# Setup of a fused attention and experts block: statistics, stack transfers and weight transposes moved, and waits removed

## The diff under test

Three things are done. In the setup, the statistics of batch 0 are worked out alone first and normalised with them; those of the other batches follow on VectorE, and their inverse roots are taken on GpSimd (`roots_of_all`) after the splits of batch 0. The stacks of batch 0 are sent part by part as GpSimd finishes each part, and the first store of parameters comes behind them. The loads of the experts' weights go from SyncE's queue to ScalarE's, after the second modulation, and their ten groups of transposes go from ahead of the first score to half steps 20 to 29 of `batch(-1)`, with ScalarE's copies. In the experts' loop, waits that other waits imply are removed: two a tile on each of TensorE, ScalarE and VectorE.

```diff
@@ -101,6 +101,7 @@
 MAP_BURST = 3
+ROOT_STEPS = 4
...
@@ -340,6 +341,8 @@
         prm_ready = sem("prm_ready")
+        x_stats_done = sem("x_stats_done")
+        root_step = sem("root_step")
...
@@ -408,6 +411,7 @@
         N_SETUP = SETUP_FFN + len(FFN_GROUPS)
+        FFN_AT = 2 * NG * GROUP - AHEAD_STEPS + 4
...
@@ -469,13 +473,6 @@
             load_const(place[:, :], place_c, more_loaded)
-            sp.dma_start(ffn_nat[:, 0, :].rearrange("p (k d) -> p k d", d=D),
-                         wg.rearrange("e i d -> (e i) d").rearrange("(k p) d -> p k d", p=P)).then_inc(ffn_loaded, 16)
-            sp.dma_start(ffn_nat[:, 1, :].rearrange("p (k d) -> p k d", d=D),
-                         wu.rearrange("e i d -> (e i) d").rearrange("(k p) d -> p k d", p=P)).then_inc(ffn_loaded, 16)
-            sp.dma_start(ffn_nat[:, 2, :].rearrange("p (e i) -> p e i", e=NE),
-                         wd.rearrange("e d i -> d e i")).then_inc(ffn_loaded, 16)
...
@@ -523,9 +520,16 @@
                         sp.wait_ge(st_ready, STEPS * (NB - 2))
+                if d is None and n == 0:
+                    for made, part in enumerate((2, 1) if i else (0, 1)):
+                        sp.wait_ge(pool_step, 3 * i + made + 1)
+                        for u in range(STACK_DMAS):
+                            if PART_OF[i][u] == part:
+                                sp.dma_start(st[0][u:P:SIDE // DK, :, :], parts[:, part, :]).then_inc(stacked[i], 16)
...
                 for u, part in enumerate(PART_OF[i]):
-                    sp.dma_start(st[n % 2][u:P:SIDE // DK, :, :], parts[:, part, :]).then_inc(stacked[i], 16)
+                    if d is not None or n or part == (0 if i else 2):
+                        sp.dma_start(st[n % 2][u:P:SIDE // DK, :, :], parts[:, part, :]).then_inc(stacked[i], 16)
...
@@ -566,6 +570,10 @@
                 if b == -1:
+                    sp.wait_ge(prm_ready, 3)
+                    sp.wait_ge(root_step, ROOT_STEPS)
+                    store_prm(slice(0, EARLY))
+                    sp.wait_ge(prm_stored, 16)
...
@@ -580,11 +588,8 @@
                     stack_shift(b + 1, 0, d)
-            sp.wait_ge(prm_ready, 2)
-            store_prm(slice(0, EARLY))
-            sp.wait_ge(prm_stored, 16)
             batch(-1)
-            sp.wait_ge(prm_ready, 3)
+            sp.wait_ge(prm_ready, 4)
...
@@ -730,16 +735,20 @@
-            def ffn_weights():
+            def second_modulation():
...
                 pe.matmul(bank[0:NB, 0:3 * D], c_t[:, :], wmod_s[:, 3 * D:6 * D], start=True, stop=True).then_inc(setup_filled, 1)
-                pe.wait_ge(ffn_loaded, 48)
-                for i, (w, c0, n, width) in enumerate(FFN_GROUPS):
-                    bank = setup_bank(SETUP_FFN + i)
-                    for m in range(n):
-                        mm = pe.transpose(bank[0:width, P * m:P * (m + 1)],
-                                          ffn_nat[:, w, width * (c0 + m):width * (c0 + m + 1)], ident[:, :])
-                    mm.then_inc(setup_filled, 1)
...
+            def turn_ffn_weights(i):
+                w, c0, n, width = FFN_GROUPS[i]
+                if i == 0:
+                    pe.wait_ge(ffn_loaded, 48)
+                if i >= 2:
+                    pe.wait_ge(setup_drained, SETUP_FFN + i - 1)
+                for m in range(n):
+                    mm = pe.transpose(ps[0:width, EXP_BANK + i % 2, P * m:P * (m + 1)],
+                                      ffn_nat[:, w, width * (c0 + m):width * (c0 + m + 1)], ident[:, :])
+                mm.then_inc(setup_filled, 1)
...
@@ -838,6 +847,8 @@
                             weigh_values(b, g, hh, d)
+                        if b == -1 and 0 <= step - FFN_AT < len(FFN_GROUPS):
+                            turn_ffn_weights(step - FFN_AT)
...
@@ -869,11 +880,13 @@
-            ffn_weights()
-            pe.wait_ge(setup_drained, N_SETUP)
+            second_modulation()
+            pe.wait_ge(setup_drained, SETUP_MOD2 + 1)
...
             pe.wait_ge(more_loaded, 16 * N_MORE)
-            for b in range(-1, FIRST):
+            batch(-1)
+            pe.wait_ge(setup_drained, N_SETUP)
+            for b in range(FIRST):
...
@@ -891,7 +904,6 @@
                 along(pe, x_loaded[m % SLOTS], lambda q: 16 * ((PAIR * q + m) // SLOTS + 1), q, d)
-                along(pe, xt_taken, lambda q: PAIR * q + m, q, d)
...
@@ -911,7 +923,8 @@
             def down(m, q, d, e):
-                along(pe, hidt_taken, lambda q: PAIR * q + m + 1, q, d)
+                if PAIR * q + m == NTILE - 1:
+                    pe.wait_ge(hidt_taken, NTILE)
...
@@ -988,21 +1001,6 @@
             act.copy(c_t[:, :], bank[:, NE:NE + NB]).then_inc(setup_drained, 1)
-            act.wait_ge(setup_filled, SETUP_MOD + 1)
-            act.copy(mod[:, :, :].rearrange("p a b -> p (a b)"), ps[:, SETUP_MOD % 2, 0:3 * NB]).then_inc(setup_drained, 1)
...
-            def ffn_weights():
-                act.wait_ge(setup_filled, SETUP_MOD2 + 1)
-                act.copy(mod_r[:, :, :].rearrange("p a d -> p (a d)"), ps[0:NB, SETUP_MOD2 % 2, 0:3 * D]).then_inc(setup_drained, 1)
-                for i, (w, c0, n, width) in enumerate(FFN_GROUPS):
-                    act.wait_ge(setup_filled, SETUP_FFN + i + 1)
-                    act.copy((wd_t if w == 2 else wgu_t[:, w, :, :])[:, c0:c0 + n, :].rearrange("p k d -> p (k d)"),
-                             ps[0:width, (SETUP_FFN + i) % 2, 0:P * n]).then_inc(setup_drained, 1)
...
-            def prm_of(n):
...
-                return prm_a if n else prm[:, 0, :]
...
@@ -1010,6 +1008,32 @@
+            normalise_first()
+            act.wait_ge(setup_filled, SETUP_MOD + 1)
+            act.copy(mod[:, :, :].rearrange("p a b -> p (a b)"), ps[:, SETUP_MOD % 2, 0:3 * NB]).then_inc(setup_drained, 1)
...
+            def second_modulation():
+                act.wait_ge(setup_filled, SETUP_MOD2 + 1)
+                act.copy(mod_r[:, :, :].rearrange("p a d -> p (a d)"), ps[0:NB, SETUP_MOD2 % 2, 0:3 * D]).then_inc(setup_drained, 1)
...
+            def load_ffn_weights():
+                act.dma_start(ffn_nat[:, 0, :].rearrange("p (k d) -> p k d", d=D),
+                             wg.rearrange("e i d -> (e i) d").rearrange("(k p) d -> p k d", p=P)).then_inc(ffn_loaded, 16)
+                act.dma_start(ffn_nat[:, 1, :].rearrange("p (k d) -> p k d", d=D),
+                             wu.rearrange("e i d -> (e i) d").rearrange("(k p) d -> p k d", p=P)).then_inc(ffn_loaded, 16)
+                act.dma_start(ffn_nat[:, 2, :].rearrange("p (e i) -> p e i", e=NE),
+                             wd.rearrange("e d i -> d e i")).then_inc(ffn_loaded, 16)
...
+            def drain_ffn_weights(i):
+                w, c0, n, width = FFN_GROUPS[i]
+                act.wait_ge(setup_filled, SETUP_FFN + i + 1)
+                act.copy((wd_t if w == 2 else wgu_t[:, w, :, :])[:, c0:c0 + n, :].rearrange("p k d -> p (k d)"),
+                         ps[0:width, EXP_BANK + i % 2, 0:P * n]).then_inc(setup_drained, 1)
...
+            def prm_of(n):
...
+                return prm_a if n else prm[:, 0, :]
...
@@ -1060,6 +1084,8 @@
                                                ps[:, bank_of(EXP_BANK, side, step), :], ACT.Exp, scale=SCALE).then_inc(exps_done, 1)
+                        if b == -1 and 0 <= step - FFN_AT < len(FFN_GROUPS):
+                            drain_ffn_weights(step - FFN_AT)
...
@@ -1075,11 +1101,12 @@
-            normalise_first()
+            act.wait_ge(prm_ready, 2)
...
             misc_drain("k", 0, None)
-            ffn_weights()
+            second_modulation()
+            load_ffn_weights()
...
@@ -1096,11 +1123,9 @@
                         along(act, xt_ready, lambda q: PAIR * q + m + 2, q, d)
-                        along(act, gu_ready, lambda q: PAIR * q + m, q, d)
...
                         along(act, gu_ready, lambda q: PAIR * q + m + 1, q, d)
-                        along(act, hid_ready, lambda q: PAIR * q + m - 1, q, d)
...
@@ -1141,24 +1166,25 @@
             settled(dve.memset(before[:, :], 0.0))
-            def moments(quarters):
...
-                for q in quarters:
-                    dve.wait_ge(x_all_loaded[q], 16)
-                    for t in range(NT // 4 * q, NT // 4 * (q + 1)):
+            def x_stats(batches):
...
+                for b in batches:
+                    if b % EARLY == 0:
+                        dve.wait_ge(x_all_loaded[b // EARLY], 16)
+                    for t in range(QT * b, QT * (b + 1)):
                         ins = dve.bn_stats(st6[:, t, :], x_all[:, t, :])
-                    settled(ins)
-                    for t in range(NT // 4 * q, NT // 4 * (q + 1)):
-                        ins = dve.bn_aggr(mv[:, t, :], st6[:, t, :])
                 settled(ins)
-                tiles = slice(NT // 4 * quarters[0], NT // 4 * (quarters[-1] + 1))
-                batches = slice(NB // 4 * quarters[0], NB // 4 * (quarters[-1] + 1))
```

(37 more changed lines are left out.)

## What the kernel has to compute

```python
mod = (_silu(c) @ wmod).reshape(16, 6, 1, 128)
sa, ca, ga, sb, cb, gb = (mod[:, i] for i in range(6))
ga = (2 * (ga >= 0) - 1) * maximum(abs(ga), 0.25)      # gb likewise
h = layernorm(x) * (1 + ca) + sa
x = x + ga * attention(h)     # softmax(q k^T / sqrt(8)) v, then Wo; biases on q, k, v, o
h = layernorm(x) * (1 + cb) + sb
x = x + gb * experts(h)       # sum over the two best of p_e * wd_e (silu(wg_e h) * (wu_e h))
```

## Baseline

| what | value |
|---|---|
| median of 3 runs | 1212.53 us (1209.67 to 1218.48) |
| profiled execution | 1209.53 us, span 1207.7 us |
| busy: TensorE (PE) | 1017.7 us, 84% |
| busy: VectorE (DVE) | 905.4 us, 75% |
| busy: ScalarE (ACT) | 805.8 us, 67% |
| busy: GpSimd (POOL) | 657.6 us, 54% |
| chain that ended last, shares | PE 46%, DVE 14%, issue 13%, POOL 10%, ACT 6% |

### One profiled run, no edit

How to read it: one execution, slowest core, us unless ns; L and a number is a source line. 1 busy time by engine, 2 the same in 40 slices (tenths; PEclk the granted TensorE clock), 3 DMA queues, 4 the chain that set the end, 5 groups by cost and what they waited for, 6 DMA issues and landing times.

```text
span 1207.7 us, 24640 instructions
## 1 busy us (share of the span) xinstructions
PE 1017.7 (84%) x6482; PEld 419.1 (35%) x6483; DVE 905.4 (75%) x2130; ACT 805.8 (67%) x1808; POOL 657.6 (54%) x909
## 2 busy tenths in 40 slices
PE   4689999988888988988988898987887687889984
PEld 2222222322222222222322222221245465667662
DVE  7788989889898988988898898979525352355554
ACT  3278888787877877877787787876854333444440
POOL 6324265574856647485564848543365555555551
PEclk9679999999999999999999999998999888999998
DMA  8222021241312122121112212120133223245576
GB/s 251 57 61 63 24 71 50 64 107 37 85 45 63 49 66 78 34 80 50 54 49 66 78 33 80 40 65 14 41 76 80 67 72 83 78 136 141 151 219 231
DMA packets 98605, 96.33 MB, mean 80 GB/s; under 512 B 21861, under 2 KB 77778, under 8 KB 98514
## 3 DMA queue, kind: packets, MB, share of 16 engines
q1 hardware_dynamic: 89810, 77.34, 23.1%
q0 software_dynamic: 8704, 17.97, 4.4%
HBM read 40.91 MB, written 28.60 MB: 58 GB/s over the span
## 4 chain that ended last, share of the span: by engine, by line
PE 46%; DVE 14%; issue 13%; POOL 10%; ACT 6%; another core or an unknown queue 4%; SPq 3%; DMA 2%; DVEq 0%; POOLq 0%; ACTq 0%
PE ps L854 10%; DVE maxes L1293 9%; PE ps L827 8%; PE ps L901 6%; PE ps L836 5%; PE ps L917 4%; ACT probs L1061 4%; PE ps L909 3%; PE ps L769 2%; POOL rest L1543 2%; PE ps L761 1%; PE ps L895 1%; PE ps L786 1%; DMA q_st<-shift_l 1%
## 5 line engine op out<-in xcount | busy, mean ns | idle before, releaser
L1293 DVE TENSOR_REDUCE maxes<-ps 128x1 f32<-128x512 f32 x1024 | 650.3, 683 | 94.5 <-PE ps L827 69.1
L1061 ACT ACTIVATE probs<-ps 128x512 f32<-128x512 f32 x1024 | 558.3, 601 | 126.6 <-PE ps L836 102.9
L854 PE MATMUL ps<-probs,v_aug 128*32 128x512 f32 x2048 | 277.3, 614 | 0.8 <-ACT o_aug L1056 0.8
L827 PE MATMUL ps<-k_st,q_st 62*128 62x512 bf16 x1024 | 206.6, 400 | 77.0 <-DVE maxes L1293 72.0
L836 PE MATMUL ps<-q_st,k_st 64*128 64x512 bf16 x1024 | 200.1, 387 | 21.1 <-ACT probs L1061 11.3
L827 PEld LDWEIGHTS ps<-k_st,q_st 62*128 62x128 bf16 x1024 | 49.4, 93 | 338.3 <-DVE maxes L1293 320.9
L1471 DVE COPY probs<-ps 88x256 f32<-88x256 f32 x144 | 60.4, 420 | 136.5 <-PE ps L909 67.7
L1580 POOL TENSOR_TENSOR shift_h<-shift_n,one 16x128 bf16<-16x128 f32 x64 | 24.9, 389 | 250.4 <-ACT shift_n L1039 249.7
L901 PE MATMUL ps<-wgu_t,probs 128*128 x288 | 125.8, 521 | 30.7 <-ACT probs L1100 17.0
L1638 POOL DMA_INDIRECT xs_d<-h,rows_o x128 | 125.2, 978 | 35.9 <-issue 35.9
L1703 POOL DMA_INDIRECT ys_d<-probs,q_st x72 | 69.8, 970 | 62.4 <-ACT probs L1110 50.6
(11 more groups left out here) (244 smaller groups left out, 1268.6 us busy)
## 6 DMA issues: line engine op xcount, KB each, us to landing
q_st<-q_parts SPq DMA_DIRECT2D x96, 128.0 KB, 2.4
k_st<-k_parts SPq DMA_DIRECT2D x96, 128.0 KB
probs<-ys_d SPq DMA_DIRECT2D x24, 256.0 KB
q_st<-xs_d SPq DMA_DIRECT2D x72, 65.0 KB
k_st<-xs_d SPq DMA_DIRECT2D x72, 65.0 KB
probs<-L_attn_x SPq DMA_DIRECT2D x4, 1024.0 KB, 8.2
x_r<-L_attn_x SPq DMA_DIRECT2D x16, 256.0 KB
x_d<-x_s SPq DMA_DIRECT2D x16, 256.0 KB
```

Of the source, the lines that this page charges most:

```text
L827: mm = pe.matmul(ps[:, bank_of(SCORE_BANK, side, step), :], q_st[bs % 2][rows, js, P * t:P * (t + 1)], k_st[bs % 2][rows, js, :], start=Tr ...
L854: mm = pe.matmul(ps[VW * i:VW * (i + 1), PV_BANK, :], v_aug[bp % 2][:, hh, GROUP * gp + i, :], probs[:, gp % 2, i, S * hh:S * (hh + 1)], s ...
L1061: act.activation(probs[:, g % 2, pair_at + side, S * t:S * (t + 1)], ps[:, bank_of(EXP_BANK, side, step), :], ACT.Exp, scale=SCALE).then_i ...
L1293: dve.tensor_reduce(maxes[g % 2][:, side, hh // 2, tile:tile + 1], ps[:, bank_of(SCORE_BANK, side, step), :], AX.X, ALU.max).then_inc(maxe ...
```

## Measured

New time over old: 1.0045, so close to no change.

The changed kernel takes 1215.45 us (median of 34 executions, 1206.84 to 1220.84), the kernel before beside it 1210.03 us (also of 34, 1200.6 to 1220.4): a ratio of 1.0045, 95% interval 1.0029 to 1.0061. The forecast was 1208 us, 1201 to 1214.

The account below looks back on a forecast made before the run. SyncE's queue was taken to bound the kernel up to the first score, GpSimd after the change. About 1.5 us left from the setup plus 3 us from the experts' loop gave 4 to 5 us: 1208 us, range 1201 to 1214.

Parts of the forecast that it names:

- The rest of the attention only shifts.: Attention after the setup: claimed to move in time only, with about 1.5 us of the setup's gain left.
- The gain of 4 to 5 us: Whole kernel: about 1.5 us left from the setup plus 3 us from the experts' loop, 0.4%.
- The setup's 4 to 5 us: Setup up to the first score matmul: start near 32.5 us instead of 37.04, a gain of 4 to 5 us.
- strongest counter-argument: Setup: weights' load contends with the stacks, half steps lose 5 us, normalisation comes late, giving 1216 us.
- The parameters' later store, "up to 1 us": Setup: the later store of the parameters may hold the next batch's normalisation by up to 1 us.
- The half steps' 2 to 3 us: First half steps of scores: ten groups of weight transposes, some 0.9 us each, add 2 to 3 us in all.
- nearly fits: Plain half step: a transpose group of some 0.9 us against the 0.79 us in which TensorE is free.
- The waits' 3 us: Experts' loop: removing implied waits saves issue time, a tenth to a fifth of 20.0 us on TensorE, 3 us.

## Afterwards

### Why the prediction was wrong

**The main cause.** The change made the kernel slower because it took 15 instructions out of VectorE's stream ahead of the attention's loop, a loop that it does not touch. The loop handles two batches an iteration, and its 336 instructions then lay over four blocks of instructions instead of three. At each of its four branches back VectorE waited for its instructions: it went on after 3.31 to 3.36 us instead of 0.29 to 0.34 us, and every batch with a branch back took 55.9 to 56.8 us instead of 52.0 to 54.8. In the trace this is 4 x 3.0 = 12 us of direct stops, and the last batch's attention was done 14.4 us later. Seven or fifteen one-column memsets at the head of VectorE's stream, which take the loop back into three blocks, brought the time on one chip from 1229.53 us to 1218.53 and 1216.72 us (ratios to the kernel before 1.0127, 1.0016 and 1.0015); fifty of them, put into the kernel before, where they push the loop's end over an edge, made that one 1.2% slower.

The Trainium skill, page "Runtime: NRT & Kernel Launch", section "Instruction fetch mechanics", says that an engine's instructions are fetched ahead only in sequence, and that a taken branch to a place outside what is held stops the engine until it is fetched. The traces agree: 10 packets of instructions an iteration with the stop, 5 without. The Trainium skill gives a block there as 16 KiB, 256 instructions. Here the measurement decides: a packet of the queue that brings the instructions has 8 KB (58 packets, 0.48 MB); in every trace with the stop, packets start when VectorE has just begun its instruction 701 and again at 830 to 833, which puts two edges 128 apart; and edges 128 apart account for all five places of the loop that were run (loop starts at 569 and 633 with the stop, 575, 583 and 584 without), while edges 256 apart do not account for the one with 50 memsets. That a loop in three blocks is held and one in four is not is what these five places show; other lengths were not tried.

**"The rest of the attention only shifts."** This is the step that failed. The forecast took code that the diff does not touch to keep its time. Its place in the stream changed, and that was worth more (11 to 13 us on one chip) than the whole gain forecast (4 to 5 us). The profile of before gave no price for it on VectorE: it shows 58 instruction packets, but VectorE passed its branches back in about 0.30 us. The same trace did hold such a stop, on ScalarE (last section), which the forecast did not look at.

**The gain of 4 to 5 us.** Without the stop the change was 7.3 us faster than the kernel before on one chip (ratio 0.9954, 0.9919 to 0.9989) and 0.8 us slower on another (1.0015, 0.9977 to 1.0053). If the stop cost its 11 to 13 us also where the change was first measured (5.4 us slower), the rest of the change gave back some 6 to 7 us there; that is an estimate from these differences. So the gain forecast is neither shown nor ruled out, and where the 7.3 us come from stays open: the setup, as the next paragraphs show, ended level.

**The setup's 4 to 5 us.** The forecast had the first score at 32.5 us, once SyncE's queue was free. GpSimd delivered k's last part at 29.85 us, as reckoned (29.7), but the first score started at 38.25 us (37.04 us before). The term that was missing is the traffic that moved along: the experts' weights, now issued on ScalarE's queue from 23.9 us on, ran beside the stacks, and k's last part came 8.4 us after its issue instead of about 2.4 us. With the load held back until the stack had landed, the first score started at 32.2 us, within 0.3 us of the forecast. The forecast's strongest counter-argument named this contention and gave 1216 us, next to the 1215.45 measured. That was luck: its parts (this contention, slower half steps, a late normalisation) cancelled in the setup, and the loss came from the loop.

**The parameters' later store, "up to 1 us".** The forecast let the later store hold batch 1's normalisation by up to 1 us. Its size was wrong: the power on GpSimd that now stands ahead of the store, which the forecast does not price, took 9.95 us for 60 columns (2.30 us for 12). Batch 1's transposes therefore came at 49.4 us instead of 46.05 us. With the weights' load held back the first score was 6 us earlier, but these transposes still came at 49.0 us, and the first sum of x1 (x plus the attention's result, made once a batch) at 140.9 us.

**The half steps' 2 to 3 us.** The forecast charged 2 to 3 us for transposing the experts' weights between the first scores. A plain group of transposes cost VectorE 0.25 to 0.30 us of waiting, close to the forecast's "nearly fits". That the later start (1.2 us) and these waits did not show at the first sum of x1 (140.2 against 140.3 us) goes with TensorE's clock: between 38 and 62 us it was granted 0.50 before, its lower level of 1.2 GHz, and 0.80 on average in the changed kernel: the lower level up to 47.5 us, by when the transposes had joined the scores, and 2.4 GHz from there. The projections of q and k took 1.02 us each instead of 2.07, and VectorE waited 0.46 and 0.45 us at them instead of 1.25 us each. Busy time by stretch (us, then PE, PEld, DVE, ACT, POOL with counts, granted clock, DMA share, GB/s), the kernel before and the changed one:

```profile
38.00:62.00 24.00, 14.37 (x41) 3.40 (x43) 19.86 (x32) 3.70 (x5) 10.57 (x11) 0.50 0.12 26
```

```profile
38.00:62.00 24.00, 16.60 (x81) 7.24 (x83) 19.74 (x32) 9.23 (x15) 12.36 (x14) 0.80 0.12 22
```

TensorE had the transposes to do in that stretch, where before it waited for VectorE between scores. In every trace with the transposes moved k's projection took 1.02 us, and in both without 2.07. That the clock made up the loss is still an argument from these rows; no run held the clock apart.

**The waits' 3 us.** The forecast gave 3 us for the waits taken out of the experts' loop. With the waits put back the kernel took 1207.17 us, without 1202.81 us, both with fifteen memsets at the head of VectorE's stream. The size would fit, but the intervals overlap, and from the last sum of x1 to the end the changed kernel took 299.6 us and the kernel before 300.7 us. So these 3 us are not shown.

### What to carry to other kernels

A loop's time can depend on where its body lies in its engine's instruction stream (here about 1% of the whole kernel): after any change ahead of a loop, compare how long each engine takes to go on after the branch back, and the packets of instructions per iteration, before the change itself is blamed; some idle instructions ahead of the loop tell within one run. When loads move to another queue, the transfers that used to come after them now run beside them, so the latency of the critical ones has to be taken with that traffic (here 8.4 us instead of 2.4). And a stage with several bounds close together can give nothing until the last one is gone: ask what ends the next wait once the first is removed.

### What the runs showed of the hardware

After a branch back VectorE went on within 0.29 to 0.34 us where its loop of 336 instructions lay in three blocks of 128, and after 3.31 to 3.39 us where it lay in four. Where the next block began four instructions on, a second stop of 1.3 us followed. ScalarE has such a stop in the kernel before as well as after: its copy at the loop's start waited for issue four times, 6.9 us before and 7.2 us after in all.

```profile
ACT o_aug L1056 <- issue: 6.9, 4, 1.9
```

```profile
ACT o_aug L1080 <- issue: 7.2, 4, 2.0
```

The packets' times say why. ScalarE's loop has 301 records, numbers 419 to 719 of its stream before and 423 to 723 after; with the edges found on VectorE and one block earlier (445, 573, 701) that is four blocks in both. The five instruction packets that every iteration has in every trace start at ScalarE's branch back, a few records behind it, and when ScalarE begins its instructions 444 to 447, 574 to 576 and 701 to 711. ScalarE went on 2.4 to 2.9 us after the branch in all of them. Read so, VectorE's loop in three blocks has no packet of its own, and the same count of blocks holds for a second engine. No run moved ScalarE's loop, so what its stop costs the kernel is not known.

GpSimd's power on 128 partitions took 2.30 us for 12 columns, 8.02 us for 48 and 9.95 us for 60, about 0.16 us for each column more, where its addition of 60 columns took 0.28 us.

The experts' weights, loading on another queue, stretched the landing of a 128 KB transfer from about 2.4 to 8.4 us: with the load held back it was 2.5 us. A 24 KB store took 6.8 us until the next load beside that traffic, and 2.5 and 2.7 us in two traces where it came behind it; that the traffic is the cause there was not tried alone.
